# A reordered beginning, partner keys and values by transfers, and the first batch's gates and sums in the last two attention steps, in a fused layer on one core

## The edit

Beginning: the second batch's first norm goes from DVE to POOL; query and key parts are produced and sent two tensors at a time; token product 0 stands ahead of the second batch's query and key products, in place of eight warming matmuls; the leading loop holds 13 token products (3 to 15) in place of 16, since the four for the partners' keys and values are gone. These come by two more transfers from slot 3 of `kv` to slot 4, in `neighbours`, ahead of the last weights and of the maxima rows of step 1.

End: in steps 14 and 15 the turned scores are issued two heads together and use four banks. The first batch's gate logits are a product of their own (`out_logits`: 16 matmuls of four columns), its gates, its products 0 to 2 and the sum of tiles 0 and 1 lie within step 15. The second batch's logits are likewise one `out_logits` after step 15, and the order of DVE, ACT and TensorE in the FFN of batch 0 is changed to match.

```diff
-WARM_S = 8
 A_BUFS = 3
-T_AT = (5, 7, 9, 11)
-O_AT = (10, 11)
+PAIRED = STEPS - 2
+FREE_ST = 16 * PAIRED + 4
...
+LEAD = (None, 3, 4, 5, None, 6, None, 7, 8, 9, 10, 11, 12, 13, 14, 15)
+TOKENS = 2 * NT
...
+        P_BANK = (1, 0, 2, 3, 7, 0, 1, 7)
+        LG_BANK = (0, 6)
+        OUT_T = (0, 1, 0, 1, 0, 4, 5, 7)
...
+            tile = 16 * step + 4 * kt + pos
+            return 3 + tile % 3 if tile < FREE_ST else 2 + (tile - FREE_ST) % 4
         def token_bank(j):
-            return 2 + j if j < 4 else 4 + j % 2
+            return 2 + j % 2 if j < 3 else 4 + j % 2
...
+                for par in range(2):
+                    sp.dma_start(kv[par::2, 4], kv[1 - par::2, 3]).then_inc(sm["kv_moved"], 16)
+            for k in range(PARTS):
+                part_out(0, k)
+                part_out(1, k)
+            part_out(2, 0)
+            part_out(3, 0)
             sp.wait_ge(qk_out[0][0], OUTS)
             load(0, 0)
-            parts_out(3)
+            for k in range(1, PARTS):
+                part_out(2, k)
+                part_out(3, k)
...
+            for t in range(QT, NT):
+                gp.tensor_scalar(xh1[:, t, :], x_sb[:, t, :], mv[:, 0, t, 0:1], rstd[:, 0, t:t + 1], ALU.subtract, ALU.mult) \
+                    .then_inc(sm["xh1_ready"], 1)
+            for i in range(2, 8):
+                b, n = i // 4, i % 4
                 gp.wait_ge(sm["part2"], i + 1)
                 gp.wait_ge(sm["resid1"], i + 1)
                 gp.wait_ge(sm["part3"], i)
-                gp.tensor_tensor(parts_mem[:, n, 2, 1, :], resid[i % 4], parts_mem[:, n, 1, 1, :], ALU.subtract) \
+                gp.tensor_tensor(parts_mem[:, n, 2, b, :], resid[n], parts_mem[:, n, 1, b, :], ALU.subtract) \
                     .then_inc(sm["part3"], 1)
...
+            part1(0)
+            part1(1)
+            part2(0)
+            part2(1)
+            part1(2)
+            nx1(1)
+            part1(3)
+            token(0)
+            part2(2)
+            part2(3)
+            part1(4)
+            part1(5)
+            part2(4)
+            part1(6)
+            part2(5)
+            part1(7)
+            token(1)
+            token(2)
+            part2(6)
+            part2(7)
+            for i, j in enumerate(LEAD):
+                if j is not None:
+                    token(j)
...
-                    if n == STEPS - 1 and kt == 3:
+                    if n == STEPS - 1 and kt == 1:
                         gate_exp(0)
...
+            for t in range(QT, NT):
+                o_copy(t)
             gate_exp(1)
-            o_copy(4)
-            o_copy(5)
-            o_copy(6)
-            o_copy(7)
             nx2(0)
-            gate_exp(2)
-            h_tanh(0, 0)
-            h_tanh(0, 1)
-            gate_exp(3)
-            h_tanh(0, 2)
-            h_tanh(0, 3)
+            for f in range(FT):
+                h_tanh(0, f)
...
+            resid1(0)
+            resid1(1)
+            part3(0)
+            part3(1)
+            for i in range(2, 8):
+                resid1(i)
...
+            def o_take(t):
+                dve.wait_ge(sm["oT"], t + 1)
+                dve.tensor_copy(oT_sb[:, t], bank(OUT_T[t]).rearrange("p (i c) -> p i c", i=4)).then_inc(sm["oT_sb"], 1)
+            def gate_logits(b):
+                g = gate[:, b]
+                lg = bank(LG_BANK[b])[:, 0:4 * QT].rearrange("p (t c) -> p t c", t=QT)
+                dve.wait_ge(sm["lg_mm"], b + 1)
+                link(dve.tensor_tensor(g, lg, rw[:, R_FB:R_FB + 4].unsqueeze(1).broadcast_to([P, QT, 4]), ALU.add))
+                link(dve.tensor_reduce(gate_r[:, b, 0], g, AX.X, ALU.max))
+                dve.tensor_tensor(g, g, gate_r[:, b, 0].unsqueeze(2).broadcast_to([P, QT, 4]), ALU.subtract) \
+                    .then_inc(sm["logits"], 1)
+            def gates(b):
+                g = gate[:, b]
+                dve.wait_ge(sm["gate_exp"], b + 1)
+                link(dve.tensor_reduce(gate_r[:, b, 1], g, AX.X, ALU.add))
+                link(dve.reciprocal(gate_r[:, b, 1], gate_r[:, b, 1]))
+                link(dve.tensor_tensor(g, g, gate_r[:, b, 1].unsqueeze(2).broadcast_to([P, QT, 4]), ALU.mult))
+            def x1_pair(k):
                 dve.wait_ge(sm["p_mm"], 2 * (k + 1))
...
                 for m in range(8):
                     j, i = m % 2, m // 2
                     t = 2 * k + j
                     if m >= 2:
                         dve.wait_ge(sm["x1_step"], 8 * k + m - 1)
-                    src = bank(OUT_BANKS[k][j])[:, OW * i:OW * i + D] if i < 3 else \
-                        bank(OUT_BANKS[k][2])[:, OW * j:OW * j + D]
-                    dve.scalar_tensor_tensor(x_sb[:, t, :], src, g[:, j, i:i + 1], x_sb[:, t, :], ALU.mult, ALU.add) \
+                    dve.scalar_tensor_tensor(x_sb[:, t, :], bank(P_BANK[t])[:, P * i:P * (i + 1)],
+                                             gate[:, t // QT, t % QT, i:i + 1], x_sb[:, t, :], ALU.mult, ALU.add) \
                         .then_inc(sm["x1_step"], 1)
...
+            for n in range(STEPS - 2):
                 step_max(n)
+            o_take(0)
+            o_take(1)
+            o_inv(STEPS - 2)
+            o_norm(STEPS - 2, (STEPS - 1) % 2, (STEPS - 1) // 2)
+            o_take(2)
+            o_take(3)
+            gate_logits(0)
+            gates(0)
+            o_inv(STEPS - 1)
+            o_norm(STEPS - 1, STEPS % 2, STEPS // 2)
+            x1_pair(0)
+            early_stats2(0)
...
-            gate_logits(0)
-            x1_pair(0)
-            gate_logits(1)
             o_inv(STEPS)
             o_norm(STEPS, 1, B * NG)
-            early_stats2(0)
             x1_pair(1)
             stats2(0)
+            gate_logits(1)
             xh2(0)
-            gate_logits(2)
+            gates(1)
             x1_pair(2)
             early_stats2(1)
             ffn(0, 0)
+            x1_pair(3)
+            stats2(1)
             ffn(0, 1)
-            gate_logits(3)
-            x1_pair(3)
+            xh2(1)
             ffn(0, 2)
-            stats2(1)
             ffn(0, 3)
-            xh2(1)
             x2(0)
...
             transposes(1, xh1, sm["xT1"], sm["xh1_ready"], QT)
-            pe.wait_ge(sm["cb_in"], 16)
-            keep_warm(0, WARM_S)
+            pe.wait_ge(sm["wb_in"], 16)
+            token_product(0)
             for i in range(4, 8):
                 qk_product(i)
-            pe.wait_ge(sm["wb_in"], 16)
-            for j in range(4):
-                token_product(j)
-            gate_row_product()
+            token_product(1)
+            token_product(2)
+            pe.wait_ge(sm["cb_in"], 16)
...
             for i in range(4 * G):
                 lead_pair(i)
-                token_product(4 + i)
+                if LEAD[i] is not None:
+                    token_product(LEAD[i])
+                if i == 0:
+                    gate_row_product()
...
+            def out_logits(b):
+                pe.wait_ge(sm["oT_sb"], QT * (b + 1))
+                for t in range(QT):
+                    for i in range(4):
+                        ins = pe.matmul(bank(LG_BANK[b])[:, 4 * t:4 * (t + 1)], oT_sb[:, t, i, :], wop[:, b, i, D:D + 4],
+                                        start=i == 0, stop=i == 3)
+                ins.then_inc(sm["lg_mm"], 1)
             def out_product(t):
-                k, j = t // 2, t % 2
-                pe.wait_ge(sm["oT_sb"], (QT, QT, NT, NT)[k])
-                if k == 0:
-                    pe.wait_ge(sm["o_norm"], STEPS)
-                elif k >= 2:
-                    pe.wait_ge(sm["x1_step"], 8 if k == 2 else 24)
-                    pe.wait_ge(sm["o_evac"], STEPS + 1)
+                if t == 1:
+                    pe.wait_ge(sm["logits"], 1)
+                elif 2 <= t < 4:
+                    pe.wait_ge(sm["st_free"], 16 * STEPS - 5 + t)
+                elif t == 6:
+                    pe.wait_ge(sm["nx2"], 1)
+                elif t == 7:
+                    pe.wait_ge(sm["x1_step"], 24)
...
+                    ins = pe.matmul(bank(P_BANK[t])[:, P * i:P * (i + 1)], oT_sb[:, t % QT, i, :], wop[:, t // QT, i, 0:D],
                                     start=True, stop=True)
...
+            def turned_pair(n, kt, j):
+                t = (n, kt + 1) if kt < QT - 1 else (n + 1, 0)
+                if t[0] == STEPS:
+                    return
+                if kt == QT - 1:
+                    pe.wait_ge(m_done[t[0] % 4][j // 2], 32 * (t[0] // 4 + 1))
+                score_t(*t, HEADS[j])
+                score_t(*t, HEADS[j + 1])
+                for f in range(2):
+                    score_t_diag(*t, HEADS[j], f)
+                    score_t_diag(*t, HEADS[j + 1], f)
...
+            def last_steps():
+                n = STEPS - 2
+                for kt in range(QT):
+                    turned_pair(n, kt, 0)
+                    weighted_behind(n, kt)
+                    turned_pair(n, kt, 2)
+                    if kt == 0:
```

(149 more changed lines are left out.)

73 lines of the change are left out of this document (26 added, 47 removed).

## The program it belongs to

```python
# x: (2, 512, 128); 16 heads of 8; then a second layer
ada = silu(t_emb) @ ada_w + ada_b
sh_m, sc_m, g_m, sh_f, sc_f, g_f = split(ada, 6)
nx = _ln(x, ln1_g, ln1_b) * (1 + sc_m) + sh_m
o1 = _mha(nx, grid_wq, grid_wk, grid_wv, grid_wo, -dist)
o2 = _mha(nx, reg_..., 0 where dist <= 1, else -1e9)
o3 = _mha(nx, ent_..., 0 where idx // 2 is the same, else -1e9)
o4 = _mha(nx, sem_..., 0)
gate = softmax(concatenate([o1, o2, o3, o4]) @ fus_wg + fus_bg)      # 4 values a token
fused = (gate_0 * o1 + gate_1 * o2 + gate_2 * o3 + gate_3 * o4) @ fus_wo
x = x + g_m * fused
nx2 = _ln(x, ln2_g, ln2_b) * (1 + sc_f) + sh_f
x = x + g_f * ((silu(nx2 @ ffn_w1) * (nx2 @ ffn_w3)) @ ffn_w2)
# second layer: linear attention with softmax on q and on k, norm, silu, product, residual
```

## The kernel as it stood

| what | value |
|---|---|
| time, median of 3 | 294.95 us (294.14 to 295.06) |
| profiled execution, its own time | 292.6 us |
| its span | 290.7 us |
| PE busy | 269.4 us, 93% |
| DVE busy | 235.6 us, 81% |
| ACT busy | 191.7 us, 66% |
| POOL busy | 95.3 us, 33% |
| mean granted TensorE clock | 0.994 of full speed |

### One profiled run, no edit

How to read it: one execution, slowest core, us unless ns; L and a number is a source line. 1 busy time by engine, 2 the same in 40 slices (tenths; PEclk the granted TensorE clock), 3 DMA queues, 4 the chain that set the end, 5 groups by cost and what they waited for, 6 DMA issues and landing times.

```text
span 290.7 us, 5987 instructions
## 1 busy us (share of the span) xinstructions
PE 269.4 (93%) x2220; PEld 133.2 (46%) x2221; DVE 235.6 (81%) x527; ACT 191.7 (66%) x375; POOL 95.3 (33%) x148
## 2 busy tenths in 40 slices
PE   8879998989999999999998999999999799998984
PEld 4446754533333333433332333423425666666863
DVE  3776798689999999999999999999212969887683
ACT  2576434868889878988887988888794321124522
POOL 5134111009679112123632763446300010304130
PEclk9999999799999999999999999999999999999999
DMA  7996983822202201110210110200000000000002
GB/s 242 236 291 196 367 240 92 250 100 57 56 2 59 58 13 47 55 37 22 58 55 3 58 39 21 56 2 4 2 0 2 0 0 3 0 1 2 0 0 76
DMA packets 17945, 20.38 MB, mean 70 GB/s; under 512 B 1942, under 2 KB 16858, under 8 KB 17502
## 3 DMA queue, kind: packets, MB, share of 16 engines
q1 hardware_dynamic: 17916, 19.99, 23.1%
HBM read 10.88 MB, written 6.82 MB: 61 GB/s over the span
## 4 chain that ended last, share of the span: by engine, by line
PE 55%; DVE 30%; ACT 5%; SPq 4%; issue 3%; DMA 2%; POOL 0%; DVEq 0%; ACTq 0%
DVE mneg L749 20%; PE ps L1179 14%; PE ps L1134 11%; PE ps L1085 6%; PE ps L1156 3%; SPq L284 3%; PE ps L1328 2%; DVE x_sb L854 2%; PE ps L1092 2%; PE ps L1034 2%; DMA stk<-mrow 2%; PE ps L1068 2%; PE ps L1339 2%; PE ps L1191 2%; PE ps L1269 1%
## 5 line engine op out<-in xcount | busy, mean ns | idle before, releaser
L749 DVE TENSOR_REDUCE mneg<-ps 128x1 f32<-128x512 f32 x256 | 159.4, 679 | 14.0 <-PE ps L1144 11.8
L570 ACT ACTIVATE parts<-ps 128x512 f32<-128x512 f32 x256 | 134.0, 591 | 25.5 <-PE ps L1156 12.1
L1156 PE MATMUL ps<-stk 63*128 63x512 bf16 x256 | 84.0, 388 | 1.7 <-ACT parts L570 0.7
L1134 PE MATMUL ps<-stk 60*128 60x512 bf16 x256 | 80.5, 387 | 4.7 <-DVE mneg L749 2.7
L1179 PE MATMUL ps<-parts,vb 128*32 128x512 f32 x512 | 68.0, 604 | 0.2 <-ACT oev L561 0.2
L1134 PEld LDWEIGHTS ps<-stk 60*128 60x128 bf16 x256 | 20.0, 93 | 70.3 <-DVE mneg L749 49.1
L363 POOL CAST mprt<-mneg 128x16 bf16<-128x16 f32 x16 | 3.4, 211 | 96.7 <-DVE mneg L749 71.5
L1166 PE MATMUL ps<-cb 64*128 64x64 bf16 (+1 forms) x256 | 29.4, 198 | 0.0
L1144 PE MATMUL ps<-cb 64*128 64x64 bf16 (+1 forms) x256 | 28.5, 198 | 0.0
L1156 PEld LDWEIGHTS ps<-stk 63*128 63x128 bf16 x256 | 21.2, 93 | 13.0 <-ACT parts L570 7.5
L1144 PEld LDWEIGHTS ps<-cb 64*128 64x128 bf16 x256 | 21.2, 97 | 10.9 <-issue 0.7
(11 more groups left out here) (162 smaller groups left out, 367.4 us busy)
## 6 DMA issues: line engine op xcount, KB each, us to landing
kv<-kv SPq DMA_DIRECT2D x2, 896.0 KB
stk<-qk_gk SPq DMA_DIRECT2D x16, 96.0 KB, 2.3
stk<-qk_gq SPq DMA_DIRECT2D x16, 96.0 KB, 2.3
stk<-qk_sk SPq DMA_DIRECT2D x16, 96.0 KB, 2.2
stk<-qk_sq SPq DMA_DIRECT2D x16, 96.0 KB, 2.2
stk<-mrow SPq DMA_DIRECT2D x64, 3.0 KB
wc<-pk_c SPq DMA_DIRECT2D x1, 1024.0 KB, 6.0
qk_gk<-parts SPq DMA_DIRECT2D x2, 384.0 KB, 3.9
```

Source lines behind the costliest of these rows:

```text
L570: act.activation(a_buf[:, (4 * n + kt) % A_BUFS, h, :], bank(st_bank(n, kt, pos)), ACT.Exp) \
L749: dve.tensor_reduce(mneg[:, step % 2, r:r + 1], bank(s_bank(step, r)), AX.X, ALU.max, negate=True) \
L1134: ins = pe.matmul(dst, stk[at:at + MROW, u, 1, pair, P * q:P * (q + 1)], stk[at:at + MROW, u, 0, pair, :], start=True, stop=u % 2 == 1)
L1156: ins = pe.matmul(bank(st_bank(step, kt, pos)), stk[at:at + MROW + PARTS, u, 0, pair, P * kt:P * (kt + 1)], stk[at:at + MROW + PARTS, u, 1 ...
```

## A guess before measuring

It took DVE's maxima to set the pace from the leading loop to step 14, then mostly TensorE to the end of the FFN. 294.95 + 1 (beginning) + 4 (end) gave about 300 us, range 294.0 to 303.5.

## On the chip

The kernel now needs 4.8% more time.

| | before | after |
|---|---|---|
| time, median (runs beside one another) | 294.81 us (4 runs) | 312.1 us (307.47 to 314.6, 4 runs) |
| profiled execution, its own time | 292.6 us | 307.47 us |
| its span | 290.7 us | 305.3 us |
| mean granted clock of the profiled execution | 0.994 | 0.978 |
| PE, DVE, ACT busy | 93%, 81%, 66% | 89%, 76%, 62% |

The ratio is 1.048, 95% interval 1.039 to 1.057: slower by far more than the noise of before. It is formed from the two quicker executions of after (307.47 and 310.37 us), since the other two are more than 1.5% above the fastest and count as slow; the medians of all four stand as 1.059 to 1. The four executions of after had mean clocks of 0.978, 0.961, 0.956 and 0.951 with spans of 305.3, 308.2, 311.7 and 312.5 us: the lower the clock, the longer. The profiled one is the shortest of them, so its trace shows less than the median's loss.

A forecast was written before the change was run, and what follows sets the result against it.

The forecast's parts named there:

- +1 for the beginning: Up to step 1: step 0 starts some 4 us earlier, but step 1, waiting for its maxima rows, starts 1 us later.
- +4 for the end: Steps 14, 15 and FFN: logit matmuls cost 7.5 us, part is given back; batch 1's FFN ends 4 us later.
- The price of 3.7 us per batch: Gate logits on TensorE: 16 f32 matmuls per batch, each two instructions with a full weight load, cost 3.7 us.
- the price of 7.5: Gate logits of both batches, on TensorE in order: 7.5 us.
- the second term that was too large: Given back at the end: about 2 us waiting for ACT in step 15, about 1.3 us of warming matmuls, some DVE gate work.
- The stated other side: Logit matmuls hide in waits, DVE work moved into step 15 leaves the path, rows no later: 291.5 us; faster 0.16.

## Review

### Why the prediction missed: right direction, right places, both too small, and a clock left out

The change was forecast slower, 300 us in 294 to 303.5; it took 312.1. The signs and both places were right. The sum was +1 for the beginning and +4 for the end; the profiled execution has +6.2 up to the last row maximum and +8.4 behind it. The two halves are real by themselves: the kernel before with the new beginning alone took 300.21 us (ratio 1.024), with the new end alone 304.99 us (1.035).

**The main cause, first half: products of four columns.** The gate logits, until now four more columns of products that ran anyway, became 16 f32 products per batch, each two instructions with a full weight load. The price of 3.7 us per batch was right: 3.73 us at the whole clock. Making them 128 columns wide changed it only to 3.84, so it is not the columns that are paid; that it is the weight load, of which each instruction has one, fits but was not varied by itself. The Trainium skill, "TensorE: Matmul & The Clock Gate", section "LDWEIGHTS (loading the stationary operand)", gives the load as columns / 1.2 in ns, so an estimate for 128 columns is 107 ns; the rows show 117 to 120 ns an instruction, load and product together, near enough. With 12 of the 16 products of each batch left out, the part behind the last maximum fell from 96.9 to 88.9 us, against 88.5 before: the narrow products, and the clock that went with them, are nearly all of the end's loss.

**The step that failed at the end: the clock.** The prediction priced every term at 2.4 GHz. In the trace the clock fell to 1.2 GHz during the first batch's logits (221.5 to 226.3 us, 4.82 in place of 3.73) and stayed there to about 231 us, in step 15, with TensorE busy all the time. With the same products 128 columns wide, same number, same weight loads, the clock stayed whole and the part behind the last maximum was 3.0 us shorter. So of the 8.4 us, about 3 are the clock, by one traced execution of each. The other 5.4 are the price of 7.5 less 2.1 that all other moves together gave back (pairs, four banks, gates in step 15, FFN order, and output products without the four columns, 1.06 us a tile where they took 1.17); 3.5 had been forecast for those, the second term that was too large. The kernel with 12 of 16 logit products left out agrees: four remaining products a batch are still 2.1 us and the part was 0.4 us longer than before, so the rest gave back about 1.7.

**The main cause, second half: the maxima rows of step 1 behind bulk transfers.** The mechanism was forecast, its size was not. These are the small transfers with step 1's row maxima, which stand in SyncE's queue behind the moves inside `kv` and 1 MB of weights. TensorE waited 7.56 us in place of 1.16, and ran at 1.2 GHz for about 4 us behind it. TensorE went on at 66.02 us in place of 61.80, 4.2 us later, and another 2.0 us were lost up to the last maximum. With the rows issued ahead of the bulk that wait vanished and the stretch from step 0 to the last maximum fell from 159.6 to 152.9 us, against 152.1 before: 6.7 of the 7.4 us. That kernel's whole gained only about 3 us (ratio 1.037), since its execution lost time to half clock before step 0. The Trainium skill, "DMA: Bandwidth & Descriptors", section "Queues, rings and completion order", says that each DMA engine takes up descriptors in ring order; what a small transfer pays is then what stands ahead of it. The trace agrees: 3 KB rows issued at 59.62 let TensorE go on only at 66.02 us, behind about 4 MB.

**The step that failed there: when the kv transfers can begin.** The prediction let step 0 begin 4 us earlier and the kv transfers 1.5 us earlier, and added 3.9 us for the two partner transfers. These two make +2.4, not the +1 that it wrote; the difference has no reason in it. Step 0 began 1.2 us earlier, and the kv transfers 1.4 us later, at 48.81 against 47.43 us. Two things were misjudged. First, the start gained less: GpSimd needed 3.63 us for the norm that took VectorE 1.10, so the second batch's input was normalised no earlier (15.47 against 15.20 us), and TensorE then waited 2.65 us for the output weights, which it had not waited for before. Second, the last product that the kv transfers need moved from the twelfth pair of the leading loop to its end, so they no longer have a lead on step 0. The delay of 4.2 us is thus these 1.4 us and 2.8 us more from the first kv transfer to the resumption (17.2 against 14.4). Of the latter 2.3 us belong to the two partner transfers, in place of the 3.9 forecast: moved behind the rows, they left 14.9 us, and a wait of 5.26 us remained. The wait grew by 6.4 us, more than the delay, because step 0 began 1.2 us earlier and was worked off about 1 us faster, at the whole clock where the kernel before had lost it.

**Why the median is 4.6 us above the profiled execution: not shown.** That execution had its half clock only in the two places above, and the slower ones have no trace. Five variants with the new beginning were traced; all show further half-clock stretches before step 0, and three of them begin step 0 at 53.3 to 54.3 us, 4.5 to 5.5 us later than the changed kernel's 48.84. The changed kernel's own runs would fit: 7.2 us lie between mean clocks of 0.978 and 0.951. The kernel before had 0.985 to 0.994 in its 14 runs beside the variants. What lets the clock fall there was not isolated: waits of TensorE for a transfer (1.95 to 2.79 us) come just ahead of most of these stretches, but the changed kernel's profiled execution had one of 2.65 us and kept its clock. The eight warming matmuls that the change removed could also matter; putting them back was not tried.

**The stated other side**, 291.5 us, asked that the rows land no later and that the small products hide in waits. Neither happened: TensorE went on 4.2 us later behind them, and the small products took their full price.

### What to carry to other kernels

Price a small transfer by what stands ahead of it in its queue, and ask from which event the bulk can start; here a later start cost 1.4 us on top of the 2.3 us of the added bytes. Do not split a few columns off an f32 product that runs anyway without pricing it: here each such product cost two instructions of 0.12 us, where the same four columns had cost some 0.03 us as part of a wide one (an estimate from 1.17 against 1.06 us for four products), and a row of such narrow products can take the clock with it. When a long wait or a stretch of narrow products is new, price what follows at half clock too, and look at the mean clock of every run before trusting one profile.

### What the runs showed of the hardware

- The clock can fall while TensorE shows no idle time: around 32 instructions of four columns its mean was 0.72 over 12 us, against 1.00 with 128 columns at the same pace. The Trainium skill, "TensorE: Matmul & The Clock Gate", section "What's actually happening", ties the clock to how busy TensorE has been; the fall to 0.50 behind 7.56 us without work agrees; the fall in step 15 came with no idle time in the rows.
- The second batch's narrow products kept the whole clock in the changed kernel (3.73 us) and lost it in the kernel before with the new end alone (5.01 us): the fall is not certain. Run times of the changed kernel spread from 307 to 315 us, with mean clocks from 0.978 to 0.951.
- GpSimd took 0.84 us (median) for a scale and shift of 128x128 f32 with one tensor input, VectorE 0.34: 2.5 times as long.
- Two SBUF to SBUF transfers of 512 KB each were issued in 1.19 us and delayed what stood behind them by 2.3 us (17.2 against 14.9 us from the first kv transfer to TensorE's resumption).
